# The call orders of five engines, written anew, and the last unit's wide rounding in two halves

## The edit

No call is added to the five lists or taken from them. The calls are put in another order on SyncE's load and store queue, ACT, POOL, DVE and PE; loops over units in the middle are written out. One wait is added to `add_bias`. The last unit's wide rounding is a call for each half instead of one for both, and the vector engine's last function is cut in three. Parts of the diff, one for each engine:

```diff
 (SyncE)
-            for j in range(BPU):
+            def load_first_x(j):
                 half = slice(TPB * j, TPB * (j + 1))
                 sp.dma_start(xs[:, 0, half], x[0][:, half]).then_inc(x_first[j], 16)
+            load_first_x(0)
+            load_first_x(1)
+            sp.dma_start(ffn_in[:], ffn_c).then_inc(f_in, 16)
+            load_x(1)
+            load_x(2)
+            sp.dma_start(turn_k_narrow[:], turn_k_c).then_inc(turn_k_in, 16)
             sp.dma_start(ident[:], ident_c).then_inc(ident_in, 16)
-            sp.dma_start(turn_k_narrow[:], turn_k_c).then_inc(turn_k_in, 16)
-            load_x(1)
             sp.dma_start(turn_q[:], turn_q_c).then_inc(turn_q_in, 16)
+            load_x(3)
             sp.dma_start(columns[:], columns_c).then_inc(c_in, 16)
-            load_x(2)
+            load_x(4)
             sp.dma_start(w_o[:], w_o_c).then_inc(w_o_in, 16)
-            sp.dma_start(ffn_in[:], ffn_c).then_inc(f_in, 16)
-            load_x(3)
-            load_x(4)
+            load_x(5)
...
 (POOL, in add_bias)
+                if u >= 2:
+                    pool.wait_ge(ob_done, count(u, 2))
...
 (POOL, the end)
             add_k(15)
             sum_outer(14)
-            add_q(15)
+            add_bias(11)
             pow2(13)
             final_sum(11)
+            add_q(15)
             sum_outer(15)
             pow2(14)
             add_bias(12)
             final_sum(12)
             add_bias(13)
             pow2(15, 0)
             pow2(15, 1)
+            final_sum(13)
             add_bias(14)
-            final_sum(13)
             final_sum(14)
...
 (DVE, the start)
             stats1(0, 0)
             stats1(0, 1)
+            stats1(1)
             widen_turn_k()
-            stats1(1)
+            stats1(2)
+            stats1(3)
             turn_k_unit(0)
             turn_q_unit(0)
-            stats1(2)
-            stats1(3)
             set_up_ffn()
+            stats1(4)
+            stats1(5)
             mask_kv(0)
...
 (DVE, the end)
             add_lepe(14)
+            gate(14)
             conv_tap(15, 0)
-            gate(14)
+            mask_kv(15)
             conv_tap(15, 1)
+            residual(14)
+            quantise_if_wide(12, is_small)
             conv_tap(15, 2)
-            quantise_if_wide(13, is_small)
-            residual(14)
-            mask_kv(15)
             stats2(14)
             invert(15, 0)
             divide(15, 0)
             invert(15, 1)
+            quantise_if_wide(13, is_small)
             divide(15, 1)
...
-            end_quantise_if_wide(is_small)
-            end_half(0)
-            end_half(1)
+            end_quantise_if_wide(0, is_small)
+            end_quantise_if_wide(1, is_small)
+            end_y(0)
+            end_yc(0)
+            end_fin(0)
+            end_yc(1)
+            end_fin(1)
...
 (PE, the start)
             key_value(0)
+            project_q(1, (hT_done, count_first(1)))
+            project_g(0)
             project_v(1, (v_done, count(0)))
-            project_q(1, (hT_done, count_first(1)))
+            attend(0)
+            transpose_h(2, (q_turned_done, count(1)))
             project_k(1, (v_done, count(1)))
-            project_g(0)
-            transpose_h(2, (q_turned_done, count(1)))
-            attend(0)
             transpose_v(1, (tap_done[-1], count(0)))
...
 (PE, the end)
             key_value(15, (kvs_done, count(14)))
+            project_o(14, (oT_done, count_last(14)))
+            project_g(15, (t2_done, count_last(14)), j=0)
             sum_v(15, (t1_done, count_last(14)))
-            project_o(14, (oT_done, count_last(14)))
+            attend(15, j=0)
             ffn(12, is_small, (v_done, count(15)))
-            attend(15, 0)
-            attend(15, 1)
+            attend(15, j=1)
             transpose_t1(15, (kvs_done, count(15)), j=0)
-            project_g(15, (t2_done, count_last(14)), j=0)
             transpose_t1(15, (q_turned_done, count(15)), j=1)
```

More of the change, by code:

```diff
@@ L300, in _ @@
             turn_h2(3)
+            swap_q(6)
+            load_x(10)
             store(1)
-            swap_q(6)
+            swap_q(7)
+            turn_h2(4)
+            load_x(11)
+            turn_h2(5)
+            swap_q(8)
+            load_x(12)
             store(2)
-            load_x(8)
-            turn_h2(4)
             store(3)
[L307 to L311, removed]
@@ L511, in _ @@
             quantise_if_small(0, is_small)
-            move_hT(4)
-            move_y(0)
             conv_outer(3)
             conv_middle(3)
+            move_y(0)
             var_eps2(1)
+            norm1(5)
+            var_eps1(6)
             move_v(4)
-            var_eps1(5)
             norm2(1)
+            move_hT(5)
             conv_middle(4)
+            quantise_if_small(1, is_small)
+            var_eps1(7)
+            round_identity()
             conv_outer(4)
-            norm1(5)
+            move_y(1)
             var_eps2(2)
[L524 to L537, removed]
+            norm1(6)
+            move_v(5)
+            norm2(2)
+            move_hT(6)
+            conv_outer(5)
+            var_eps1(8)
+            conv_middle(5)
+            quantise_if_small(2, is_small)
+            var_eps2(3)
+            move_y(2)
+            norm1(7)
             norm2(3)
             move_v(6)
-            var_eps1(7)
-            conv_middle(6)
+            move_hT(7)
             conv_outer(6)
             quantise_if_small(3, is_small)
-            norm1(7)
+            conv_middle(6)
+            move_y(3)
             var_eps2(4)
-            move_hT(7)
-            move_y(3)
+            move_v(7)
+            norm1(8)
+            var_eps1(9)
             norm2(4)
-            move_v(7)
-            var_eps1(8)
+            move_hT(8)
             conv_middle(7)
@@ L648, in _ @@
             end_quantise(1, is_small)
-            end_move_y()
+            end_move_y(1)
         @block.gpsimd
@@ L770, in _ @@
             pow2(3)
+            add_q(5)
             add_bias(2)
-            add_q(5)
-            final_sum(2)
[L774 to L780, removed]
-            final_sum(3)
[L782 to L790, removed]
+            sum_outer(5)
@@ L791, in _ @@
+            pow1(8)
+            add_k(6)
+            final_sum(1)
+            pow2(4)
+            add_bias(3)
+            add_q(6)
+            final_sum(2)
+            pow1(9)
+            add_k(7)
+            add_q(7)
+            pow2(5)
+            sum_outer(6)
+            final_sum(3)
+            pow1(10)
+            add_bias(4)
+            sum_outer(7)
+            add_k(8)
+            add_bias(5)
+            pow1(11)
+            pow2(6)
+            add_q(8)
             add_k(9)
+            add_q(9)
@@ L913, in end_half, with end_fin @@
                                         ALU.add).then_inc(end_yc_done[j], 1)
+            def end_fin(j):
+                s, half = LAST % 2, slice(TPB * j, TPB * (j + 1))
                 dve.wait_ge(end_yc_done[j], 1)
@@ L1127, in _ @@
-            mask_kv(8)
-            add_lepe(7)
-            stats1(10)
-            gate(7)
-            stats1(11)
-            turn_q_unit(9)
-            turn_k_unit(9)
-            quantise_if_wide(6, is_small)
-            residual(7)
-            conv_tap(9, 0)
-            stats2(7)
-            invert(8)
-            conv_tap(9, 1)
-            divide(8)
-            conv_tap(9, 2)
+            mask_kv(4)
+            residual(3)
+            turn_k_unit(5)
+            stats2(3)
+            quantise_if_wide(2, is_small)
@@ new lines, in _ @@
+            invert(4)
+            conv_tap(5, 0)
+            divide(4)
+            conv_tap(5, 1)
+            mask_kv(5)
+            turn_q_unit(6)
+            conv_tap(5, 2)
+            add_lepe(4)
+            invert(5)
+            gate(4)
+            divide(5)
+            turn_k_unit(6)
+            quantise_if_wide(3, is_small)
+            residual(4)
+            stats1(9)
+            stats2(4)
+            turn_q_unit(7)
+            conv_tap(6, 0)
+            add_lepe(5)
+            conv_tap(6, 1)
@@ new lines, in _ @@
+            gate(5)
+            conv_tap(6, 2)
+            mask_kv(6)
+            turn_k_unit(7)
+            residual(5)
+            stats1(10)
+            stats2(5)
+            quantise_if_wide(4, is_small)
+            invert(6)
+            conv_tap(7, 0)
+            divide(6)
+            conv_tap(7, 1)
+            mask_kv(7)
+            conv_tap(7, 2)
+            turn_q_unit(8)
+            add_lepe(6)
+            stats1(11)
+            gate(6)
+            turn_k_unit(8)
+            invert(7)
@@ new lines, in _ @@
+            quantise_if_wide(5, is_small)
+            residual(6)
+            divide(7)
+            turn_q_unit(9)
+            stats2(6)
+            conv_tap(8, 0)
+            add_lepe(7)
+            conv_tap(8, 1)
+            gate(7)
+            mask_kv(8)
+            conv_tap(8, 2)
```

(131 more changed lines are left out.)

434 lines of the change are left out of this document (195 added, 239 removed).

## What the kernel has to compute

```python
x = x + attn(_layernorm(x))
#   q, k, v, o_gate = h @ Wq.T, h @ Wk.T, h @ Wv.T, h @ Wg.T      (8 heads of 16)
#   q, k turned by RoPE
#   num = q @ (k^T v) * scale + sum(v);  den = q . sum(k) * scale + S
#   o = (num / den + conv5(v) + b) * o_gate;   return o @ Wo.T
x = x + ffn(_layernorm(x))
#   x_q = (x.astype(bf16) / s_in).astype(float8_e4m3fn);  k_q = (kernel / s_k).astype(float8_e4m3fn)
#   y = (x_q @ k_q) * (s_in * s_k);   return y.astype(bf16) + bias
```

## The kernel as it stood

| | before |
|---|---|
| time, median of 3 runs | 165.68 us (165.59 to 165.69) |
| span of the profiled execution | 163.9 us |
| PE busy | 151.8 us (93%), 1047 matmuls |
| DVE busy | 147.5 us (90%), 275 instructions |
| GpSimd (POOL) busy | 136.4 us (83%), 164 instructions |
| ACT busy | 125.6 us (77%), 344 instructions |
| DMA queue of the loads and stores | 14.99 MB, 33.5% of 16 engines' span |
| chain that ended last | PE 53%, DVE 25%, issue 11%, ACT 5%, POOL 3%, DMA 2% |
| granted PE clock, mean | 0.985 |

### Profiler output for the unedited kernel

How to read it: one execution, slowest core, us unless ns; L and a number is a source line. 1 busy time by engine, 2 the same in 40 slices (tenths; PEclk the granted TensorE clock), 3 DMA queues, 4 the chain that set the end, 5 groups by cost and what they waited for, 6 DMA issues and landing times.

```text
span 163.9 us, 3671 instructions
## 1 busy us (share of the span) xinstructions
PE 151.8 (93%) x1047; PEld 123.2 (75%) x1047; DVE 147.5 (90%) x275; ACT 125.6 (77%) x344; POOL 136.4 (83%) x164
## 2 busy tenths in 40 slices
PE   7899999999999999999999999999999999996830
PEld 2377789778878788887979777988888798875510
DVE  1378999999999999999999999999999989999814
ACT  4669581968898888889899798799576976666880
POOL 1467686968999798999999799989879969797991
PEclk9999999999999999999999999999999999999985
DMA  4912430040261527142741715452140402313305
GB/s 149 304 69 64 88 91 18 2 96 4 56 169 34 132 63 216 42 123 74 191 167 32 192 34 157 110 155 61 41 130 0 98 4 59 103 31 86 142 1 192
DMA packets 16390, 15.51 MB, mean 95 GB/s; under 512 B 8944, under 2 KB 10352, under 8 KB 16368
## 3 DMA queue, kind: packets, MB, share of 16 engines
q1 hardware_dynamic: 15936, 14.99, 33.5%
q10 hardware_dynamic: 432, 0.26, 0.5%
HBM read 5.02 MB, written 4.19 MB: 56 GB/s over the span
## 4 chain that ended last, share of the span: by engine, by line
PE 53%; DVE 25%; issue 11%; ACT 5%; POOL 3%; DMA 2%; DVEq 0%; ACTq 0%; POOLq 0%
DVE acc L985 7%; PE bank L1357 6%; PE bank L1301 6%; PE bank L1292 5%; PE bank L1319 5%; PE bank L1272 5%; PE bank L1281 5%; PE p_num L1330 5%; PE p_num L1338 5%; PE bank L1347 3%; PE bank L1309 3%; DVE st L948 3%; DVE x L1037 2%; DVE st L1047 2%; PE bank L1264 2%
## 5 line engine op out<-in xcount | busy, mean ns | idle before, releaser
L985 DVE SCALAR_TENSOR_TENSOR acc<-bank,columns,acc 128x510 f32<-128x510 f32 (+1 forms) x48 | 34.5, 719 | 0.4 <-ACT outer L408 0.2
L378 ACT ACTIVATE h<-xs,nmr,rs 128x128 f32<-128x128 f32 x64 | 26.3, 483 | 1.9 <-POOL nmr L669 1.8
L436 ACT ACTIVATE h<-x,nmr,rs 128x128 bf16<-128x128 f32 x60 | 24.7, 483 | 2.8 <-POOL nmr L680 2.2
L722 POOL TENSOR_TENSOR acc<-acc,outer 128x508 f32<-128x508 f32 x16 | 20.3, 1271 | 4.7 <-DVE acc L985 4.7
L666 POOL TENSOR_TENSOR rs<-ve,minus_half 128x4 f32<-128x4 f32 (+1 forms) x17 | 16.7, 979 | 6.8 <-ACT ve L369 6.8
L677 POOL TENSOR_TENSOR rs<-ve,minus_half 128x4 f32<-128x4 f32 (+1 forms) x17 | 16.6, 978 | 6.7 <-ACT ve L427 6.6
L970 DVE TENSOR_TENSOR k_turned<-bank,turn_k 128x1024 f32<-128x1024 f32 x16 | 19.5, 1218 | 2.3 <-PE bank L1281 2.1
L706 POOL TENSOR_TENSOR qT<-q_turned,q_swapped 128x512 f32<-128x512 f32 x16 | 20.4, 1277 | 0.6 <-DMA q_swapped<-q_turned 0.6
L713 POOL TENSOR_TENSOR k<-k_turned 128x512 f32<-128x512 f32 x16 | 20.4, 1274 | 0.5 <-DVE k_turned L970 0.5
L1319 PEld LDWEIGHTS bank<-v,k 128*128 128x128 f32 x128 | 16.6, 190 | 4.6 <-issue 4.1
L958 DVE TENSOR_TENSOR q_turned<-bank,turn_q 128x1024 f32<-128x1024 f32 x16 | 19.4, 1214 | 0.0
(11 more groups left out here) (78 smaller groups left out, 333.4 us busy)
## 6 DMA issues: line engine op xcount, KB each, us to landing
q_swapped<-q_turned SPq DMA_DIRECT2D x32, 128.0 KB, 2.4
xs<-in_x_dram SPq DMA_DIRECT2D x15, 256.0 KB, 3.5
out_dram<-ob SPq DMA_DIRECT2D x15, 256.0 KB, 2.3
xs<-in_x_dram SPq DMA_DIRECT2D x2, 128.0 KB, 2.8
turn_q<-in_turn_q_dram SPq DMA_DIRECT2D x1, 256.0 KB, 3.8
out_dram<-ob SPq DMA_DIRECT2D x2, 128.0 KB, 1.7
h2T<-h SPq DMA_TRANSPOSE x14, 2.4
w_qk<-in_w_qk_dram ACTq DMA_DIRECT2D x1, 128.0 KB, 2.9
```

The costliest lines, as they stand in the source:

```text
L378: last = nc.scalar.activation(h[:, s, t], xs[:, u % NX, t], ACT.Identity, scale=rs1[:, s, t:t + 1], bias=nmr1[:, s, t:t + 1])
L436: last = nc.scalar.activation(h2[:, s3, t], x2[:, u % 4, t], ACT.Identity, scale=rs2[:, s, t:t + 1], bias=nmr2[:, s, t:t + 1])
L985: nc.vector.scalar_tensor_tensor(out=part, in0=p_vT[:, :, lo + off:hi + off], scalar=conv_w[:, k:k + 1], in1=part, op0=ALU.mult, op1=ALU.a ...
```

## Expected

PE was taken to bound the kernel between 8 and 148.3 us, with DVE close behind. The sum was 165.7 - 0.6 (end) + 0.5 (start) - 0.6 (middle) = 165.0 us, between 163.4 and 166.8.

## Timing with the edit

Run time went up by 1.8%.

The changed kernel takes 168.35 us (168.26 to 169.11, 4 runs) against 165.63 us, 2.7 us slower. The ratio, estimated over all runs and not from the two medians, is 1.018 with a 95% interval of 1.0168 to 1.0192. The span of the profiled execution grew from 163.9 to 166.5 us. The amount of work is the same: the busy times of the page differ by 1 us at most, and each of its engines has as many busy instructions as before; the 14 more of its first line are not counted as busy.

A forecast was written before the change was run, and what follows sets the result against it.

The forecast's parts named there:

- The middle: 8 to 148.3 us: only waits can go; DVE's earlier statistics and PE's waits gain 0.6 us.
- The start: Before PE's first transpose: identity loaded behind about 0.32 MB more, some 1.4 us; with some slack, 0.5 us lost.
- the statistics that DVE does ahead of the first turn of k: At the start: they fill DVE's idle 2.11 us and feed the 0.6 us gain counted in the middle.
- The end: After PE's matmuls of the middle: its 1.00 us wait for unit 15's masked kv goes, POOL then limits; 0.6 us gained.
- a rival: Start: late identity carried to the end, middle gives nothing back, 166.5 us; slower by over 0.2% had chance 0.31.
- The wide rounding in halves: In a branch this input does not take, so nothing is computed less; no time was counted for it.

## Review

### Why the prediction was wrong

It forecast 165.0 us and the kernel took 168.35 us. The sum had three terms: 0.6 us gained at the end, 0.5 us lost at the start, 0.6 us gained in the middle. Measured by the lag of the same calls in the two traces, the start lost 0.4 us, the middle lost 1.4, and the end lost about 0.8 more.

**The middle is the step that failed.** I said that only waits can go, since the matmuls are the same, and that PE had but 0.93 us of idle time to win, and I counted 0.6 us of gain. I read the idle time as a bound on the change; it bounds the gain alone. A new order can make waits that weren't there, and with PE over 99% busy from 8 to 148.3 us new ones count. PE's idle time there went from 0.93 to 2.63 us. The lag was 0.4 us when v of unit 1 was transposed and 1.8 us at the key-value product of unit 15 (145.38 to 147.22 us).

The trace shows two new waits above all. PE waits 1.03 us for the quantised unit 2: it is quantised 4.1 us later than before, and PE reaches its fp8 product only 2.8 us later. And PE waits 0.35 us for the masked kv of unit 2. DVE now masks it behind the wait for the rounded fp8 weights, the reading of the scale's flag and a branch; POOL rounds these weights ten us later than before (ready at 34.69 instead of 24.70 us), and DVE idles 0.76 us.

What the two are worth was tested, and it isn't what the trace shows for them. With this mask earlier, and PE's fp8 product of unit 2 behind the next product, 0.67 us had been won by 38 us, which the mask alone explains, and 0.48 us of it was left at unit 15. The change of place of the fp8 product gave nothing: its wait of 1.03 us became 0.32 us there and 0.87 us at the projection of v. With its data dependence taken away altogether (it multiplied zeros, and unit 2's output lacked its second layer) the time stayed at 168.35 us. ACT, which works its list in order, still waited 1.27 us for the transposed activations before it copied y, and PE's remaining lead of 0.46 us went at the fp8 product of unit 4, as the DMA transpose of that unit took as much longer (3.2 instead of 2.7 us). With the start put back on two engines, moving this mask and all of PE's calls of the chain ended both waits in the chain and won 0.7 us by unit 15, no more than the mask alone had won at first, as PE then waited 1.31 us for POOL's sum of q. With five single orders put back at once (identity, two in the middle, two at the end) the kernel took 167.76 us, so 0.6 of 2.7 us was won back.

So the main cause of the slowdown is that the new lists bring PE and ACT to calls whose inputs another engine or a DMA delivers just later: PE's idle time in the middle grew by 1.7 us, and this stage lost 1.4 of the 2.6 us by which the profiled execution is longer. About 0.5 us of that was won back by two swaps, most or all of it by the mask. The rest is placed by the trace in the fp8 chain, where the projection of v now follows the product that frees its bank after 1.4 instead of 4.1 us; no edit won it back, so that this is its cause is not shown. Whether moving ACT's quantisation and the copy of y of unit 2 together would do it was not tried. The slow transpose of unit 2 (4.0 us to landing, 2.4 us before) is an untested part of it: at 2.4 us it would have landed before ACT was free to quantise.

**The start had the right size by luck, and half of the reason.** The sum put 0.32 MB ahead of the identity, some 1.4 us. The diff puts 608 KB there (one load of 64, two of 256 and one of 32 KB), 2.8 us at the same 222 GB/s, and the identity did land about 2.7 us later (3.53 + 3.8 us against 1.66 + 3.0 us). The slack was larger than thought as well, about 1.8 us from its landing to PE's first transpose, and so that transpose was 0.96 us late, the first projection of k 0.64 us, and the lag 0.39 us after a part was made up, against the 0.5 us counted. What I took for a gain, the statistics that DVE does ahead of the first turn of k, was a second cause: they wait for the load of unit 3. With the identity alone loaded early, PE waited 0.87 us for that turn, and the time was 168.9 us. And I had the statistics pay back in the middle; with the new loads and DVE calls alone put into the kernel before, nothing came back: it took 167.4 us, 1.7 us more, and PE was as late at unit 15 (2.14 us) as at unit 1 (2.13 us). That run also had a price that I had left out: after 2.05 us without work PE was granted 0.58 of its clock for 4 us. Its two executions with the higher mean clock were only 1.2 us slower than the kernel before. In the changed kernel's own profile the clock stayed at 1.00 in the start, so this is no part of its 2.6 us.

**The end is the second step that failed**: 0.6 us of gain was counted, and 0.8 us was lost. PE's wait for the masked kv fell from 1.00 to 0.24 us, as said, and POOL was solid behind it. But the term looked at one wait and not at the chain to the last store. A branch of the unused rounding now lies between the last reciprocal and the last division, and while that reciprocal is 1.65 us late (151.28 to 152.93 us), the division is 1.96 us late (151.57 to 153.53 us). The profile puts the division's 0.35 us of idle time down to a PE transpose, but the only PE transpose that the division waits for is that of unit 13, long done, so I read it as the branch; that was not tested. ACT takes variances of unit 15 ahead of the quantisation of unit 14, and its last norms start 0.5 us later still; the last half is stored behind unit 14. With these last two orders put back the kernel took 167.92 us, 0.43 us less, and its trace ascribes that to the store alone.

I had named a rival, that the late identity is carried to the end and the time is 166.5 us. Its mechanism is right for the kernel before, where the new start alone was carried to the end; in the changed kernel the start accounts for 0.4 us. It misses the time by 1.9 us, since it held the middle to be at worst unchanged and kept the gain at the end. The wide rounding in halves was said to cost nothing, for it lies in a branch that isn't taken; it was not run alone.

### What to carry to other kernels

Where one engine is over 99% busy, its idle time bounds what a new order can gain and says nothing of what it can lose; read for each call in the new lists how far it now stands behind the call that feeds it, on every engine that works in order, and forecast a loss when the distances shrink. A stall seen in the trace is not the price of a single call: here, one of 0.35 us was worth 0.67 us at first, and one of 1.03 us nothing. Before one is repaired, list what waits next in the same chain (here the quantisation, the copy of y, and the bank of v), since the wait may move there. Where the start varies from execution to execution, compare two profiles by the lag gained since a call that closes the start, and not by the end alone. A part of lists that were made together can't be put back by itself without looking at the others: the old start on two of five engines cost 2.6 us more.

### What the runs showed of the hardware

- DVE's bf16 sum of two SBUF tiles (128x256) took 0.28 us alone and 0.51 to 1.16 us beside POOL's sum; in three kernels it ended 0.15 us after the POOL instruction, whenever it had started (160.66 after 160.51, 162.74 after 162.59, 162.81 after 162.66). The Trainium skill, SBUF — State Buffer, section "SBUF: two separate sides", says that such a pair of instructions takes the shared ports in turn, each for its whole length. The traces agree.
- PE's granted clock was 0.58 from 8 to 12 us after an idle time of 2.05 us, and 0.65 (14 to 16 us) and 0.75 (16 to 20 us) behind one of 2.41 us that ended at 14.11 us; in two other runs with an idle time of 2.41 us, and in the changed kernel with one of 1.76 us, it stayed at 1.00. Where it fell it was at 0.50, the lower of its two levels (1.2 GHz), from 8 to 11 us in the one run and from 15 to 18 us in the other. The Trainium skill, TensorE: Matmul & The Clock Gate, section "What's actually happening", tells that the clock is gated by recent activity; the runs agree in so far as each fall came behind idle time.
- The DMA transpose of unit 2 landed 4.0 us after its issue and the median one 2.4 us; a 256 KB load had been issued 1.24 us behind it. In all nine profiles with the new lists the longest was 4.0 to 4.5 us, and in the two with the old lists 3.1 us. In the changed kernel a load stood 1.65 us behind another transpose, which landed after 2.7 us, and 1.55 us behind a third, which landed after 2.4 us. The cause was not tested.
- The spread of the new start is wide: with it the kernel before ran in 166.79 to 168.07 us, against 165.56 to 165.98 us with its own. In the profiles of the changed kernel and its edited forms that keep the new loads, the first projection of k starts at 7.85 to 8.86 us.
- Behind the semaphore of the fp8 weights DVE reads a flag and passes a branch that isn't taken. Where this semaphore was met late, DVE's next instruction started 1.15 to 1.23 us after POOL's last one on the weights (34.69 to 35.92, 35.04 to 36.19 and 34.92 to 36.08 us); where it had been met 11 us before, DVE did not idle.
